# Second convolution: four small operations on row statistics made for 368 and 32 columns at once

### What does this kernel compute?

```python
x = x + gnn(layernorm(x), edges)        # two SAGE convolutions
z = layernorm(x)                        # (x - mean) / sqrt(var + eps)
weights = z @ wr + br                   # one number per row
idx = top_k(weights, 25000)[:-1]        # 24,999 rows are selected
y = gelu(z[idx] @ w1 + b1) @ w2 + b2
x = x + z                               # every row
x[idx] = x[idx] + y * weights[idx]      # selected rows
```

### What does the change do?

In each group the reciprocal of 1 + rstd (line 936), the product of the dot product with rstd (937), the product for word 1 (940) and the addition of br (941) are taken out. rstd and the raw dot products are written straight into words 1 and 2 of `stat`. A new function makes the left-out steps in place for many columns: for the 368 columns of the head ahead of the turn of group 94, and for the 32 columns of the last eight groups after the first turn of the feed-forward stage. It makes 1 + rstd anew into scratch space, so it has five operations. The copy of the mean (938) stays in each group and moves ahead of the dot products. The waits of the queue that stores the statistics now count two steps instead of 100.

```diff
-            sp.wait_ge(b["tab"], HEAD_GROUPS)
+            sp.wait_ge(b["tab"], 1)
...
-            sp.wait_ge(b["tab"], NG)
+            sp.wait_ge(b["tab"], 2)
...
             def router_b(g, s, ends=True):
 
                 dve.wait_ge(b["sqrt"], g + 1)
-                v.reciprocal(RR[0:R, s, 0:TN], RT[0:R, s, 0:TN]).then_inc(b["rstd"], 1)
+                rstd = stat[:, ds(TN * g, TN), 1]
+                v.reciprocal(rstd, RT[0:R, s, 0:TN]).then_inc(b["rstd"], 1)
                 dve.wait_ge(b["rstd"], g + 1)
-                v.tensor_scalar(RP[0:R, s, 0:TN], RR[0:R, s, 0:TN], 1.0, None, ALU.add)
-                v.scalar_tensor_tensor(NMR[0:R, s, 0:TN], MV[0:R, s, 0:TN, 0], -1.0, RR[0:R, s, 0:TN],
+                v.tensor_scalar(RP[0:R, s, 0:TN], rstd, 1.0, None, ALU.add)
+                v.scalar_tensor_tensor(NMR[0:R, s, 0:TN], MV[0:R, s, 0:TN, 0], -1.0, rstd,
                                        ALU.mult, ALU.mult).then_inc(b["nmr"], 1)
-                dots(s).then_inc(b["dot"], 1)
+                v.tensor_copy(stat[:, ds(TN * g, TN), 0], MV[0:R, s, 0:TN, 0])
+                dots(s, lambda k: stat[:, ds(TN * g + k, 1), 2]).then_inc(b["dot"], 1)
                 if ends:
                     edge_ends(g + 4, s, b, False)
-                dve.wait_ge(b["dot"], g + 1)
-                v.reciprocal(rcp[:, s, :], RP[0:R, s, 0:TN])
-                v.tensor_tensor(wdot[:, s, :], wdot[:, s, :], RR[0:R, s, 0:TN], ALU.mult).then_inc(b["prod"], 1)
-                v.tensor_copy(stat[:, ds(TN * g, TN), 0], MV[0:R, s, 0:TN, 0])
-                dve.wait_ge(b["prod"], g + 1)
-                v.tensor_tensor(stat[:, ds(TN * g, TN), 1], RR[0:R, s, 0:TN], rcp[:, s, :], ALU.mult)
-                v.tensor_scalar(stat[:, ds(TN * g, TN), 2], wdot[:, s, :], br_col[:, 0:1], None, ALU.add).then_inc(b["tab"], 1)
+
+            def finish_stats(first, end, groups):
+
+                scale, router, scrap = stat[:, first:end, 1], stat[:, first:end, 2], stage[0:R, 0:end - first]
+                dve.wait_ge(b["dot"], groups)
+                after(v.tensor_scalar(scrap, scale, 1.0, None, ALU.add), b["prod"])
+                v.tensor_tensor(router, router, scale, ALU.mult)
+                after(v.reciprocal(scrap, scrap), b["prod"])
+                v.tensor_tensor(scale, scale, scrap, ALU.mult)
+                after(v.tensor_scalar(router, router, br_col[:, 0:1], None, ALU.add), b["tab"])
...
+            finish_stats(0, HEAD_COLS, HEAD_GROUPS)
             turn_b(NG - 6, 0, NG // 2 - 3, False, spread=True)
...
             dve.wait_ge(b["base"], NG)
+            finish_stats(HEAD_COLS, NC, NG)
             repair(fb, True)
```

More of the change, by code:

```diff
@@ L904, in x1_b, with dots @@
                 last.then_inc(b["aggr"], 1)
-            def dots(s):
+            def dots(s, at):
                 for k in range(TN):
                     last = v.scalar_tensor_tensor(G[0:R, s, k, :], X[0:R, s, k, :], MV[0:R, s, k, 0:1], wr_row[:, :],
-                                                  ALU.subtract, ALU.mult, accum_out=wdot[:, s, k:k + 1])
+                                                  ALU.subtract, ALU.mult, accum_out=at(k))
                 return last
@@ L916, in router_rows @@
                 v.scalar_tensor_tensor(NMR[0:R, s, 0:TN], MV[0:R, s, 0:TN, 0], -1.0, RR[0:R, s, 0:TN], ALU.mult, ALU.mult)
-                then(dots(s))
+                then(dots(s, lambda k: wdot[:, s, k:k + 1]))
                 then(v.tensor_tensor(wdot[:, s, :], wdot[:, s, :], RR[0:R, s, 0:TN], ALU.mult))
```

### Where does the old version spend its time?

One profiled execution on the slowest core, in us unless ns is written; L12 is line 12 of the kernel. 1 busy time (PEld: TensorE's weight loads), 2 busy tenths in 40 slices (PEclk: granted clock), 3 DMA queues, 4 the chain that ended last, 5 costly groups with the idle time before them and its releaser, 6 DMA issues.

```text
span 3115.8 us, 76806 instructions
## 1 busy us (share of the span) xinstructions
PE 3010.6 (97%) x23436; PEld 2905.3 (93%) x23437; DVE 2341.6 (75%) x7803; ACT 1940.2 (62%) x3933; POOL 2052.9 (66%) x2341
## 2 busy tenths in 40 slices
PE   2999999999998999999999998999999999999998
PEld 2999999999998999999999988898999999989997
DVE  7888888888875999999999987876555555555543
ACT  2988888888884666666666655444544445445443
POOL 5666666666645565656666555777777777777873
PEclk9999999999999999999999999999999999999999
DMA  5777777777766888888888873211222112222220
GB/s 136 189 194 191 194 195 194 195 194 194 192 175 176 239 238 235 241 235 241 232 240 237 238 215 89 51 42 41 48 42 46 41 40 47 43 45 51 45 50 22
DMA packets 471653, 448.14 MB, mean 144 GB/s; under 512 B 172093, under 2 KB 426780, under 8 KB 471574
## 3 DMA queue, kind: packets, MB, share of 16 engines
q1 hardware_dynamic: 341574, 259.34, 29.9%
q0 software_dynamic: 127600, 184.74, 24.8%
q10 hardware_dynamic: 2400, 3.15, 0.3%
HBM read 316.97 MB, written 130.37 MB: 144 GB/s over the span
## 4 chain that ended last, share of the span: by engine, by line
PE 76%; POOL 11%; issue 8%; DVE 2%; DMA 1%; ACT 1%; SPq 1%; POOLq 0%; DVEq 0%; ACTq 0%
PE ps L1514 15%; PE ps L1516 15%; PE ps L1515 15%; PE ps L1528 14%; PE ps L1521 6%; POOL sb_HB L422 4%; PE ps L1668 3%; PE ps L1669 3%; PE ps L1670 3%; POOL sb_SG L422 2%; POOL result L504 2%; POOL rest_rows L511 2%; PE ps L1543 2%; POOL sb_pool_scrap L386 0%; POOL sb_G L422 0%
## 5 line engine op out<-in xcount | busy, mean ns | idle before, releaser
L422 POOL DMA_INDIRECT sb_G<-hidden,sb_idx x500 | 522.8, 1046 | 215.8 <-issue 174.8
L422 POOL DMA_INDIRECT sb_G<-in_x,sb_idx x500 | 523.3, 1047 | 175.4 <-issue 175.1
L714 DVE TENSOR_TENSOR sb_U<-ps,sb_U 128x500 fp32r<-128x500 f32 x800 | 501.7, 670 | 179.9 <-ACT sb_U L1282 179.0
L1282 ACT ACTIVATE sb_U<-ps 128x500 fp32r<-128x500 f32 x800 | 436.3, 587 | 264.3 <-PE ps L1528 200.9
L1528 PE MATMUL ps<-sb_S,sb_G 128*128 128x100 f32 x4000 | 483.2, 277 | 36.2 <-ACT sb_G L1301 21.6
L1528 PEld LDWEIGHTS ps<-sb_S,sb_G 128*128 128x128 f32 x4000 | 470.6, 195 | 37.8 <-issue 20.1
L1161 DVE TENSOR_TENSOR sb_U<-sb_GL,sb_U 128x500 fp32r<-128x500 f32 x408 | 277.5, 682 | 268.6 <-ACT sb_U L1447 266.1
L1514 PE MATMUL ps<-sb_f_hi,sb_U 128*125 128x256 f32 x1632 | 464.5, 285 | 8.0 <-DVE sb_U L1161 7.7
L1515 PE MATMUL ps<-sb_f_lo,sb_U 128*125 128x256 f32 x1632 | 460.0, 282 | 0.0
L1516 PE MATMUL ps<-sb_f_hi,sb_U 128*125 128x256 f32 x1632 | 459.3, 281 | 0.0
L1446 ACT ACTIVATE sb_GL<-ps,sb_fb_col 128x500 f32<-128x500 f32 x408 | 277.4, 680 | 230.8 <-PE ps L1670 185.4
(11 more groups left out here) (303 smaller groups left out, 8719.1 us busy)
## 6 DMA issues: line engine op xcount, KB each, us to landing
sb_X<-in_x SPq DMA_DIRECT2D x200, 448.0 KB
hidden<-sb_O SPq DMA_DIRECT2D x100, 448.0 KB
sb_X<-hidden SPq DMA_DIRECT2D x100, 448.0 KB
result<-sb_O SPq DMA_DIRECT2D x100, 448.0 KB
sb_X<-in_x SPq DMA_DIRECT2D x200, 52.0 KB
sb_edge_tab<-edge_records SPq DMA_DIRECT2D x500, 2.0 KB
sb_G<-in_x,sb_idx POOLq DMA_INDIRECT x500
sb_G<-hidden,sb_idx POOLq DMA_INDIRECT x500
```

The costliest lines, as they stand in the source:

```text
L422: gp.indirect_dma_start(out=out_t[:, j], out_offset=None, in_=table, in_offset=bass.IndirectOffsetOnAxis(ap=offsets[:, j:j + 1], axis=0), ...
L714: v.tensor_tensor(lo[:, s, d, :], banks[bank][:, 0:GN], hi[:, s, d, :].bitcast(fp32), ALU.subtract).then_inc(e["lo"], 1)
L1282: s_.activation((XTH if own else ATH)[:, s, d, :], banks[bank][:, 0:GN], ACT.Copy).then_inc(e["hi"], 1)
```

### What were the times without the change?

| what | value |
|---|---|
| median of 3 runs | 3119.7 us (3117.21 to 3120.9) |
| the profiled execution's own time | 3117.58 us |
| its span | 3115.8 us |
| TensorE busy over the span | 3010.6 us, 97% |
| VectorE busy | 2341.6 us, 75% |
| ScalarE busy | 1940.2 us, 62% |
| GpSimd busy | 2052.9 us, 66% |
| chain that ended last | PE 76%, POOL 11%, issue 8%, DVE 2% |
| DVE by fortieths of the span | 7888888888875999999999987876555555555543 |
| PE by fortieths of the span | 2999999999998999999999999998999999999998 |

### Did it help?

Run time stayed within half a per cent, up by 0.19%.

| | before | after |
|---|---|---|
| median of 17 runs each | 3121.34 us (3117.01 to 3125.33) | 3127.03 us (3124.28 to 3130.0) |
| profiled execution, its span | 3117.58 us, 3115.8 us | 3124.28 us, 3122.6 us |
| VectorE busy over the span | 2341.6 us | 2297.6 us |
| TensorE busy over the span | 3010.6 us | 3013.5 us |

The ratio of after to before is 1.0019, with a 95% interval of 1.0012 to 1.0027: some 5.9 us slower, interval 3.7 to 8.4 us. VectorE has 44 us less to do, and the kernel ends later.

The account below looks back on a forecast made before the run. TensorE was taken to bound the kernel where the change acts, VectorE behind the head's wide operations. 1 us lost, 2.2 us won and perhaps 0.3 us lost were summed as 1 to 2 us less: 3118.3 us, range 3114 to 3122 us.

Parts of the forecast that it names:

- The second finish priced as 0.3 us: 32-column finish behind turn 0 of the feed-forward stage, where VectorE has room: perhaps 0.3 us lost.
- The steady stretch: From 1100 to 1800 us TensorE sets the time; less VectorE work only lengthens its wait, so nothing is gained.
- The saving per turn: Small operations removed from each of 100 turns: some 0.37 us per turn, about 37 us of VectorE in all.
- The head's finish: Five 368-column operations ahead of group 94: 3 to 4 us of VectorE, at most 1 us lost by TensorE.
- The idle time that was to absorb the lateness: Soon after the head's wide operations, VectorE stands idle for 5.75 us, waiting for TensorE's answer.
- A slow reciprocal: Wide reciprocal or strided operands cost several times the estimate, delaying threshold, lists and first feed-forward gathers: about 3124 us.
- The gain in the last turns: Behind the head's wide operations VectorE binds; some six turns lose 0.37 us each, 2.2 us won.
- the forecast's first two terms: At most 1 us lost by TensorE at the head's wide operations; 2.2 us won in some six turns behind.

### Why was the prediction wrong?

The forecast was 3118.3 us, 1 to 2 us less than before, with a range of 3114 to 3122 us. Measured were 3127.03 us against 3121.34 us in the same runs, ratio 1.0019 (1.0012 to 1.0027). The change came out slower by more than its uncertainty, and the median lies above the range. The forecast's own terms (1 us lost, 2.2 us won, 0.3 us lost) add up to 0.9 us less and not to 1 to 2 us less; that slip is small beside the error.

**Main cause.** The finish of the last 32 columns stands behind turn 0 of the feed-forward stage, and SyncE, the engine that issues the stores, waits for it before it raises the signal on which all engines wait ahead of turn 1. TensorE stands idle for 3.36 us there, where it had not paused before, and comes back at the lower clock for about 5 us. The stretch from the end of turn 0 to the first step of the search in turn 1 went from 8.90 to 13.94 us. With SyncE's wait put behind its signal, and all wide operations kept, the wait was gone, the stretch took 9.18 us and the kernel was 1.9 us above before (ratio 1.0006, 0.9997 to 1.0015). With only this second finish in the kernel it was 5.6 us above (ratio 1.0018, 1.0009 to 1.0027). With the kernel before and one scrap write in the finish's place it was 2.5 us above (1.0008, 0.9999 to 1.0017), and the stretch took 12.08 us.

**The step that failed: the second finish priced as 0.3 us.** The forecast said that the 32-column finish stands in a stage where VectorE has room, and put perhaps 0.3 us on it; it cost 5.04 us in that stretch of the trace. The operations were priced rightly: with the signal out of their way the stretch was 0.28 us longer than before. What the forecast did not follow was the semaphore `tab`, whose last step now lies in the second finish. The diff itself shows that SyncE waits for it directly ahead of its repair step, and that VectorE makes its own repair step directly behind the finish. "VectorE has room in this stage" answers whether an operation costs time, not who waits for its end.

**The steady stretch: right.** TensorE was said to set the pace there, so nothing would be gained. Its 84 turns took 775.60 us before and after; VectorE was busy for 38.1 us less from 1100 to 1800 us (615.59 instead of 653.66 us), and its wait for ScalarE ahead of the low part grew from 33.1 to 75.9 us.

**The saving per turn: somewhat small.** It was said to be 0.37 us, from the starts in the timeline. VectorE's busy time fell by 38.1 us in 76 turns, 0.50 us each. Off the path that changes nothing.

**The head's finish: right in kind, too small.** It was priced at 3 to 4 us of VectorE and at most 1 us of TensorE. It took 5.1 us, of which the reciprocal alone is 2.44 us: the price came from a product and a comparison over 368 columns (0.54 and 0.85 us), and a reciprocal is not of that kind. TensorE then waited 1.45 us for low parts at 1835.20 us, where it had not waited before. The idle time that was to absorb the lateness, 5.75 us ahead of the threshold, was still 3.56 us; the loss came ahead of it, since TensorE needs the low parts sooner than VectorE needs TensorE's answer. A slow reciprocal had been named as the way to a slower kernel, and it did cost something: in the kernel with only the head made wide, the stretch from there to the end of turn 0 was 2.98 us longer (1.9 us above before; its interval reaches below zero). That is more than TensorE's new wait; where the rest arises was not followed. The price of at most 1 us was the second term that was too small, and the slower end that was named for it, through late lists of rows, was not tried.

**The gain in the last turns: wrong.** VectorE was said to bind there, since it was busy for 36 of 40 us, so that six turns would gain 2.2 us. With the small operations taken from the last eight groups alone, and nothing wide ahead of them, the stretch from group 94 to the end of turn 0 took 113.61 us, against 113.13 us before and 113.14 us with only the late signal added. No gain shows, though two traces of the same program can differ by 0.67 us there; 2.2 us would have shown. Part of the time went into new waits, since low parts now begin behind 0.2 to 0.4 us of idle time for ScalarE. A busy share of nine tenths did not mean that VectorE set the pace. Only behind the wide finish, where VectorE was late, did the missing small operations seem to help: the stretch took 116.11 us with them, and 114.55 and 115.22 us in two traces without them. With the whole change it ended 1.4 us behind before, where the forecast's first two terms put it 1.2 us ahead.

Head and junction together give 1.42 + 5.04 = 6.5 us in the trace, beside the 5.9 us of the runs. How much of the 5.04 us is idle time and how much is the lower clock was not tried apart. By the starts of the matmuls there are 3.36 us of idle time and, over about a dozen matmuls that began 0.42 instead of 0.23 us apart, some 2.3 to 2.5 us of lower clock; together that is 0.6 to 0.9 us more than the stretch grew.

### What carries over to other kernels?

A saving is worth something only where the engine sets the pace, and a high busy share does not show that; a kernel with the saving alone does. When work is moved behind a point where it used to be complete, follow each semaphore that counts it to everyone who waits for it, and read what stands behind that wait on the waiting engine: here a queue's wait for its data stood in front of a signal for all engines. Waits on a queue should stand directly ahead of the transfer that needs them, and never ahead of a signal that doesn't. Work taken from an engine that already waits in each turn is worth nothing there, and the wide form that replaces it has to be placed where the engine behind it can do without its next result.

### What did the runs show of the hardware?

- VectorE's reciprocal is dear when it is wide. It took 0.35 us over 32 columns and 2.44 us over 368, 6.2 ns for each further column, where adding a constant took 0.20 and 0.50 us, 0.9 ns for each further column. Over 4 columns the two cost the same (0.17 us each, lines 936 and 929 before), so the small form hid it. The Trainium skill, "VectorE: DVE Perf Modes", section "First, the fixed hardware budget", says that the reciprocal is an iterated division with a repeat count of 8. No trace shows the iteration itself; its price here, 6.2 against 0.9 ns for each column, is about 7 times that of the addition, which is near that count.
- A signal from VectorE over SyncE to TensorE, with a branch on a loaded number on the way in the program, took 1.41 to 1.44 us from the end of VectorE's operation to TensorE's first matmul, in three traces (1936.21 to 1937.62 us in the kernel after, 1934.95 to 1936.36 us with only the second finish, 1934.38 to 1935.82 us with only the late signal).
- 3.36 us of idle TensorE were followed by about 5 us at half clock, and 3.34 us with only the second finish by as long (granted clock 0.50 from 1935 to 1940 us). Behind 2.35 us with only the late signal, the first matmuls began 0.23 to 0.33 us apart, and then 3.3 us at half clock followed. Where TensorE did not pause at this junction, the granted clock stayed at 1.00.
